# Denominators of the memory term from two bf16 halves in place of one f32 product

## The chip, the cores and the metric

The kernel runs on the 8 cores of one Trainium2 chip, each core with its own two sequences of the batch of 16 and no traffic between cores. The metric is device microseconds of the slowest core.

## The reference, cut to what matters

One layer: `x = x + attention(layernorm(x))`, then `x = x + ffn(layernorm(x))`. The change is in the "memory" half of the attention (4 heads of 256, D = 1024, S = 2048):

```python
sq = jax.nn.elu(q) + 1.0
A_mem = einsum('bhsd,hde->bhse', sq, mem) / (einsum('bhsd,hdo->bhso', sq, z) + 1e-06)
out = g * A_mem + (1.0 - g) * attn      # g = sigmoid(betas)
```

The second einsum is the denominator: for every token and head the sum over the 256 head elements of `sq * z`. The inputs hold `mem` and `z` of zeros, which the kernel does not use: it computes both products in full.

## The kernel before, in words

Nearly every product is an f32 one made from bf16 halves: `a = ah + al`, `b = bh + bl`, and the three products `ah*bh + ah*bl + al*bh` are summed in PSUM. A high half is a cast that ScalarE writes (`copy` to a bf16 tile), a low half is a subtract on VectorE (`f32 - high`). Four stages follow one another on every engine: setup (fold W2*W1 to one matrix, split the weights), projection (q, k, v and the memory term), attention, tail (output projection, second layernorm, folded ffn).

The projection takes the tokens in 8 blocks `n` of 512. In a block TensorE makes 24 tiles `i` of 128x512 (0 to 7 are q, 8 to 15 k, 16 to 23 v), each of 24 matmuls (8 chunks times 3 products) at L765, into bank `T % 4` with `T = 24n + i`. A tile `T + 4` may start when VectorE has read tile `T` (`bank_free`). Every engine has its own program, and the order of each is written out by hand; what joins them is a semaphore per kind of step.

For a q tile (`i < 8`) ScalarE casts the tile to its high half (L632) and takes exp to `eb` (L637); VectorE subtracts for the low half (L682), clips `eb` (L691), makes `sqf = elu(q) + 1` (L694), and multiplies by the column of `z`: for even `i` into `zb` (L701), for odd `i` adding to it (L706). So after an odd `i`, `zb` (f32, two buffers by head) holds `sq * z` summed over the two 128-row halves of head `h = i // 2`. One tile later ScalarE casts `sqf` (`sq_hi`, L612) and VectorE subtracts (`sq_lo`, L653) to `sqhl`.

`a_mem(a)`, with `a = 4n + h`, 32 of them in the kernel, follows on TensorE after the tiles 3, 5, 7 and 9 of a block: 12 bf16 matmuls of `memhl` by `sqhl` (L736) into banks 4 and 5, then the denominator: `onesf` (128x128 of ones, f32) by `zb`, f32 128x512, into bank 6 (L743), which sums `zb` over the partitions and puts the sum on all of them. Its semaphore is `pe_am`. Then ScalarE adds 1e-6 to `denb` (`den_copy`, L619), VectorE inverts it (L659) and forms the two outputs (L665, `am_out`), and GpSimd stores them (`store_am`, L787). ScalarE and VectorE run `den_copy` and `am_out` at the head of tiles 4, 6, 8 and 10. In the same tiles the two helpers `stat_pe` (L284) and `stat_copy` (L294) spread the statistics of the next block, and from tile 8 on VectorE and ScalarE normalise the next block (`ln_sub`, `ln_hi`, `ln_lo`, L225 to L242).

Helpers record the line of the instruction inside them. `onesf` is also used at the ends of setup and of attention blocks (L493 to L525, L1096 to L1105), which stay.

Of the kernel before, what the change touches and what calls it, by code (L numbers as in the profile page):

```python
# [7 lines left out]
BF16 = mybir.dt.bfloat16  # L8
AF = mybir.ActivationFunctionType
OP = mybir.AluOpType  # L10
# [16 lines left out]
def _build_nc():  # L27
# [55 lines left out]
    cmb = sb(es, "cmb", 128, BF16)  # L83
    onesf = sb(es, "onesf", 128)
    invd = sb(es, "invd", 128)
    boT = sb(es, "boT", NCH)
    b2T = sb(es, "b2T", NCH)
    beT = sb(es, "beT", NCH)
# [61 lines left out]
    act_sqh = sem("act_sqh")  # L150
    dve_sql = sem("dve_sql")
    dve_t = sem("dve_t")
    pe_am = sem("pe_am")
    act_den = sem("act_den")
    dve_am = sem("dve_am")
# [374 lines left out]
    def setup_gpsimd(e):  # L530
        e.memset(small[:, 0:1], EPS).then_inc(pool_ones, 1)
        e.memset(small[:, 1:2], 1e-6).then_inc(pool_ones, 1)
        e.memset(onesf[:], 1.0).then_inc(pool_ones, 1)
        e.memset(invd[:], 1.0 / D).then_inc(pool_ones, 1)
        store_m(e, 0)
        for k in range(24, 32):
            e.wait_ge(dve_wsl, k + 1)
            e.dma_start(out=wo_s[:, :, k - 24, :],
                        in_=wost[:].rearrange("p (a d) -> p a d", a=2)
                        ).then_inc(st_wo, 16)  # L540
        store_m(e, 1)
# [19 lines left out]
    sqf = [sb(e2, f"sqf{i}", 512) for i in range(2)]  # L561
    sqhl = [sb(e2, f"sqhl{i}", 1024, BF16) for i in range(4)]
    zb = [sb(e2, f"zb{i}", 512) for i in range(2)]
    denb = sb(e2, "denb", 512)
    amb = [sb(e2, f"amb{i}", 512) for i in range(4)]

# [39 lines left out]
    def proj_scalar(e):  # L606
        def sq_hi(n, i):
            u, h = 8 * n + i, i // 2
            e.wait_ge(dve_sq, u + 1)
            if 4 * n + h >= 2:  # L610
                e.wait_ge(pe_am, 4 * n + h - 1)
            e.copy(sqhl[2 * (h % 2) + i % 2][:, 0:512],  # L612
                   sqf[i % 2][:]).then_inc(act_sqh, 1)

        def den_copy(a):
            e.wait_ge(pe_am, a + 1)
            if a >= 1:
                e.wait_ge(dve_am, 2 * a)
            e.activation(denb[:], pb[6][:], AF.Identity, bias=small[:, 1:2]  # L619
                         ).then_inc(act_den, 1)  # L620

        for n in range(NBLK):
            for i in range(24):
                T = 24 * n + i
                if i in (4, 6):
                    den_copy(4 * n + i // 2 - 2)
                if i in (8, 10):
                    den_copy(4 * n + i // 2 - 2)
                e.wait_ge(pe_qkv, T + 1)
                if T >= 4:  # L630
                    e.wait_ge(st_qkv[T % 4], stored(T))
                e.copy(qst[T % 4][:, 0:512], pb[T % 4][:]).then_inc(act_hi, 1)  # L632
                if i < 8:
                    u = 8 * n + i
                    if u >= 2:
                        e.wait_ge(dve_sq, u - 1)
                    e.activation(eb[i % 2][:], pb[T % 4][:], AF.Exp  # L637
                                 ).then_inc(act_e, 1)
                if i in (3, 6) and n + 1 < NBLK:
                    stat_copy(e, n + 1, i // 6, pb[7])  # L640
                if 1 <= i <= 8:
                    sq_hi(n, i - 1)
                if 8 <= i < 16 and n + 1 < NBLK:
                    ln_hi(e, n + 1, i - 8, lnr[(n + 1) % 2])
                if i == 21 and n + 2 < NBLK:
                    stat_sd(e, n + 2)

    def proj_vector(e):
        def sq_lo(n, i):
            u, h = 8 * n + i, i // 2  # L650
            e.wait_ge(act_sqh, u + 1)
            t = sqhl[2 * (h % 2) + i % 2]
            e.tensor_tensor(t[:, 512:1024], sqf[i % 2][:], t[:, 0:512],  # L653
                            op=OP.subtract).then_inc(dve_sql, 1)

        def am_out(a):
            h = a % 4
            e.wait_ge(act_den, a + 1)
            e.reciprocal(denb[:], denb[:]).then_inc(dve_rz, 1)  # L659
            e.wait_ge(dve_rz, a + 1)  # L660
            for c in range(2):
                k = 2 * (a % 2) + c
                if a >= 2:
                    e.wait_ge(st_am[k], 16 * (a // 2))
                e.scalar_tensor_tensor(amb[k][:], pb[4 + c][:],  # L665
                                       gt[:, h:h + 1], denb[:],
                                       op0=OP.mult, op1=OP.mult
                                       ).then_inc(dve_am, 1)

        for n in range(NBLK):  # L670
            for i in range(24):
                T = 24 * n + i
                u = 8 * n + i
                if i in (4, 6):
                    am_out(4 * n + i // 2 - 2)
                if i in (8, 10):
                    am_out(4 * n + i // 2 - 2)
                if i < 8:
                    e.wait_ge(act_e, u + 1)
                else:  # L680
                    e.wait_ge(act_hi, T + 1)
                e.tensor_tensor(qst[T % 4][:, 512:1024], pb[T % 4][:],  # L682
                                qst[T % 4][:, 0:512], op=OP.subtract
                                ).then_inc(dve_lo, 1)
                if T == 0:
                    e.wait_ge(st_wo, 16 * 8)
                    for k in range(8):
                        e.wait_ge(st_m[k], 32)
                if i < 8:
                    h, a = i // 2, 4 * n + i // 2  # L690
                    e.tensor_scalar(eb[i % 2][:], eb[i % 2][:], 1.0, None,  # L691
                                    op0=OP.min).then_inc(dve_e, 1)
                    e.wait_ge(dve_e, u + 1)
                    e.scalar_tensor_tensor(sqf[i % 2][:], pb[T % 4][:], 0.0,  # L694
                                           eb[i % 2][:], op0=OP.max,
                                           op1=OP.add).then_inc(dve_sq, 1)
                    e.wait_ge(dve_sq, u + 1)
                    if i % 2 == 0:
                        if a >= 2:
                            e.wait_ge(pe_am, a - 1)  # L700
                        e.tensor_scalar(zb[h % 2][:], sqf[0][:],  # L701
                                        zT[:, 2 * h:2 * h + 1], None,
                                        op0=OP.mult).then_inc(dve_t, 1)
                    else:
                        e.wait_ge(dve_t, u)
                        e.scalar_tensor_tensor(zb[h % 2][:], sqf[1][:],  # L706
                                               zT[:, 2 * h + 1:2 * h + 2],
                                               zb[h % 2][:], op0=OP.mult,
                                               op1=OP.add).then_inc(dve_t, 1)
                if 1 <= i <= 8:  # L710
                    sq_lo(n, i - 1)
                if n + 1 < NBLK:
                    if 8 <= i < 16:
                        ln_sub(e, n + 1, i - 8, lnr[(n + 1) % 2])
                    if 9 <= i < 17:
                        ln_lo(e, n + 1, i - 9, lnr[(n + 1) % 2])
                if n + 2 < NBLK:
                    if 17 <= i < 21:
                        stat_tile(e, 4 * (n + 2) + i - 17)
                    if i == 22:  # L720
                        stat_rs(e, n + 2)

    def proj_tensor(e):
        def a_mem(a):
            h = a % 4
            e.wait_ge(dve_sql, 2 * a + 2)
            if a == 0:
                e.wait_ge(dve_be, 1)
                e.wait_ge(dve_m, 15)
            if a >= 1:  # L730
                e.wait_ge(dve_am, 2 * a)
            for c in range(2):
                for k in range(2):
                    for p in range(3):
                        o = (p // 2) * 2048 + (2 * h + k) * 256 + c * 128
                        inst = e.matmul(  # L736
                            pb[4 + c][:], memhl[:, o:o + 128],
                            sqhl[2 * (h % 2) + k][:, (p % 2) * 512:
                                                  (p % 2) * 512 + 512],
                            start=(k == 0 and p == 0),  # L740
                            stop=(k == 1 and p == 2))
            e.wait_ge(dve_t, 2 * a + 2)
            e.matmul(pb[6][:], onesf[:], zb[h % 2][:], start=True,  # L743
                     stop=True).then_inc(pe_am, 1)

        for n in range(NBLK):
            lnt = lnr[n % 2]
# [737 lines left out]
```

## Time and profile before

| what | us |
|---|---|
| median of the 3 runs shown | 3454.31 |
| the 3 runs | 3035.23, 3454.31, 3604.91 |
| the profiled execution's own time | 3049.88 |
| its span, slowest core (core 6) | 3048.3 |
| spans of its 8 cores | 3021.1 to 3048.3 |

The profile shows one execution on its slowest core, so durations and waits below belong to the 3049.88 us, not to the median. Besides the span, 1.6 us of that time lie around it. PE is TensorE's matmul side, PEld its weight loads, DVE VectorE, ACT ScalarE, POOL GpSimd, SP the queue of SyncE. A matmul's duration in a row runs from its start until its end has left the array, so that neighbours overlap; what one costs TensorE is the distance between starts, which the chain of waits shows.

### The profile page before, as it was taken

Reading aid. Unit: us, or ns where it says so; the run is one execution under the profiler, and the core shown is the slowest. Engines: PE = TensorE matmul, PEld = TensorE weight load, DVE = VectorE, ACT = ScalarE, POOL = GpSimd, SP = SyncE. Lnnn points to the kernel's source line nnn. Section 1 sums busy time; section 2 is a strip of 40 time slices with the busy share of each in tenths; the row PEclk is TensorE's granted clock in tenths of the full one; section 3 lists DMA queues with packets and bytes.
Section 4 is the critical chain, followed back from the end, with each engine's and each line's share of the span. In section 5 each row is a group of like instructions: output and inputs, shape, how many; then the busy total and the mean of one; then the engine's idle time right before and its main releaser. Section 6 shows DMA issues by size and latency. Waiting matters only on the chain.

```text
span 3048.3 us, 45116 instructions; the slowest of 8 cores (3021.1 to 3048.3 us)
## 1 busy us (share of the span) xinstructions
PE 2993.2 (98%) x14704; PEld 1454.3 (48%) x14704; DVE 1748.6 (57%) x2540; ACT 1025.2 (34%) x1861; POOL 966.6 (32%) x992
## 2 busy tenths in 40 slices
PE   8989999999999999999999999999998999999998
PEld 3444444444444444444455555555554444444443
DVE  5556664636364645535288888888887343323332
ACT  3334431222222221212166666666664111101110
POOL 0000022121212121121146667656767332223221
PEclk8899999999999999999999999999999999999999
DMA  7777833132323232212442333223324322222101
GB/s 209 200 222 198 239 110 113 65 109 70 107 69 108 71 109 80 90 59 67 155 141 70 108 101 133 76 90 119 117 93 127 99 83 77 77 80 76 52 18 49
DMA packets 102646, 322.91 MB, mean 106 GB/s; under 512 B 14864, under 2 KB 16144, under 8 KB 96016
## 3 DMA queue, kind: packets, MB, share of 16 engines
q1 hardware_dynamic: 73360, 227.73, 24.4%
q0 software_dynamic: 29056, 92.30, 8.9%
q8 instruction: 121, 1.98, 0.3%
q14 instruction: 109, 0.89, 0.1%
HBM read 210.93 MB, written 109.05 MB: 105 GB/s over the span
## 4 chain that ended last, share of the span: by engine, by line
PE 95%; DVE 1%; issue 1%; POOL 1%; DMA 0%; ACT 0%; SPq 0%; DVEq 0%; ACTq 0%; POOLq 0%
PE pb L765 33%; PE pb L1046 11%; PE pb L515 11%; PE pb L1083 11%; PE pb L1317 11%; PE pb L1337 11%; PE pb L736 3%; PE pb L1063 1%; PE pb L1105 1%; PE pb L743 1%; PE pb L1096 1%; POOL ssac L1390 1%; DVE pring L1011 1%; DMA w1f<-w 0%; PE pb L1026 0%
## 5 line engine op out<-in xcount | busy, mean ns | idle before, releaser
L765 PE MATMUL pb<-ln,ra 128*128 128x512 bf16 x2560 | 644.4, 380 | 0.0
L1124 POOL TENSOR_TENSOR psr<-psr,sring 128x512 f32<-128x512 f32 (+3 forms) x288 | 351.4, 1220 | 206.5 <-ACT sring L948 196.2
L682 DVE TENSOR_TENSOR qst<-pb,qst 128x512 bf16<-128x512 f32 x192 | 132.7, 691 | 484.9 <-ACT qst L632 336.7
L765 PEld LDWEIGHTS pb<-ln,ra 128*128 128x128 bf16 x2560 | 251.2, 98 | 310.9 <-issue 21.0
L515 PE MATMUL pb<-w2hl,w1hl 128*128 128x512 bf16 x1536 | 359.6, 401 | 21.1 <-DVE w2hl L437 20.4
L632 ACT CAST qst<-pb 128x512 bf16<-128x512 f32 x192 | 112.6, 586 | 687.6 <-PE pb L765 687.6
L765 PE MATMUL pb<-rb,ln 128*128 128x512 bf16 x1536 | 332.8, 379 | 0.0
L1011 DVE TENSOR_TENSOR pring<-sring,pring 128x512 bf16<-128x512 f32 (+1 forms) x320 | 319.9, 1000 | 0.0
L798 POOL DMA_DIRECT2D qk_s<-qst x128 | 88.1, 688 | 654.9 <-DVE qst L682 654.9
L1337 PE MATMUL pb<-ln,rb 128*128 128x512 bf16 x1344 | 293.5, 379 | 0.0
L515 PEld LDWEIGHTS pb<-w2hl,w1hl 128*128 128x128 bf16 x1536 | 156.2, 102 | 223.6 <-issue 103.7
L765 PEld LDWEIGHTS pb<-rb,ln 128*128 128x128 bf16 x1536 | 150.3, 98 | 181.2
L971 DVE TENSOR_TENSOR mxr<-pb,mxr 128x512 f32<-128x512 f32 (+3 forms) x288 | 171.5, 595 | 103.9 <-ACT sring L935 102.9
L935 ACT COPY sring<-pb 128x512 f32<-128x512 f32 (+1 forms) x320 | 166.8, 521 | 177.9 <-PE pb L1046 81.6
L1083 PE MATMUL pb<-pring,rb 128*128 128x512 bf16 (+2 forms) x960 | 204.7, 351 | 5.8 <-DVE pring L1011 4.9
L1337 PEld LDWEIGHTS pb<-ln,rb 128*128 128x128 bf16 x1344 | 131.5, 98 | 163.3 <-issue 8.0
L946 ACT ACTIVATE pring<-sring 128x512 bf16<-128x512 f32 (+1 forms) x320 | 182.2, 569 | 76.7 <-DVE sring L997 69.1
L1083 PE MATMUL pb<-pring,ra 128*128 128x512 bf16 (+2 forms) x960 | 204.8, 350 | 0.5 <-DVE pring L1011 0.5
L1046 PE MATMUL pb<-rb 128*128 128x512 bf16 (+2 forms) x960 | 205.1, 350 | 0.0
L1046 PE MATMUL pb<-ra 128*128 128x512 bf16 (+2 forms) x960 | 201.1, 349 | 0.2 <-DVE mxr L971 0.2
L765 PE MATMUL pb<-ln,rb 128*128 128x512 bf16 x512 | 194.0, 379 | 0.0
L997 DVE TENSOR_TENSOR sring<-sring,pb 128x512 f32<-128x512 f32 (+1 forms) x320 | 190.2, 594 | 0.0
(120 smaller groups left out, 3710.4 us busy)
## 6 DMA issues: line engine op xcount, KB each, us to landing
w1f<-w SPq DMA_DIRECT2D x64, 512.0 KB, 4.0
qk_s<-qst POOLq DMA_DIRECT2D x128, 256.0 KB, 2.5
w2f<-w2t SPq DMA_DIRECT2D x64, 256.0 KB, 4.4
xnat<-x SPq DMA_DIRECT2D x32, 512.0 KB, 4.3
xT<-xt SPq DMA_DIRECT2D x64, 256.0 KB, 8.1
am_s<-amb POOLq DMA_DIRECT2D x64, 256.0 KB, 4.0
v_s<-qst POOLq DMA_DIRECT2D x128, 128.0 KB, 2.4
ra<-qk_s SPq DMA_DIRECT2D x16, 1024.0 KB, 12.0
```

Of the source, the lines that this page charges most:

```text
L515: inst = e.matmul(pb[it][:], a_, b_, start=(c == 0 and p == 0), stop=(c == NI - 1 and p == 2))
L765: inst = e.matmul(pb[T % 4][:], st_, mv_, start=(c == 0 and p == 0), stop=(c == NCH - 1 and p == 2))
L935: e.copy(sl(g, c0), pb[g % 3][:, c0:512]).then_inc(act_s, 1)
L946: e.activation(pl(g, 0, c0), sl(g, c0), AF.Exp).then_inc(act_ph, 1)
L971: e.tensor_tensor(mx[:, c0:512], pb[g % 3][:, c0:512], mx[:, c0:512], op=OP.max).then_inc(dve_mx, 1)
L997: e.tensor_tensor(sl(g, c0), sl(g, c0), pb[(3, 7)[n % 2]][:, c0:512], op=OP.subtract).then_inc(dve_sub, 1)
L1011: e.tensor_tensor(pl(g, 1, c0), sl(g, c0), pl(g, 0, c0), op=OP.subtract).then_inc(dve_pl, 1)
L1046: inst = e.matmul(pb[g % 3][:, c0:512], reg[:, ko:ko + 128], reg[:, qo + c0:qo + 512], start=(c == 0 and p == 0), stop=(c == 1 and p == 2 ...
L1083: inst = e.matmul(pb[4 + c][:, c0:512], reg[:, vo:vo + 128], pl(g, p % 2, c0), start=(i == 0 and p == 0), stop=(g == LAST[n] and p == 2))
L1124: e.tensor_tensor(ps[:, c0:512], ps[:, c0:512], sl(g, c0), op=OP.add).then_inc(pool_sum, 1)
L1317: inst = e.matmul(bank[:], ra[:, so:so + 128], reg[:, mo:mo + 512], start=(c == 0 and p == 0), stop=(c == NCH - 1 and p == 2))
L1337: inst = e.matmul(bank[:], rb[:, so:so + 128], ln_tile(n, p % 2, c), start=(c == 0 and p == 0), stop=(c == NCH - 1 and p == 2))
```

## The change

The f32 product of L743 gives way to two bf16 products. ScalarE casts `zb` to a high half (`z_hi`), VectorE subtracts for the low half (`z_lo`), both into one new tile `zhl` (bf16, 128x1024), in the steps `i` = 2, 4, 6, 8 of a block, one tile after `zb` is complete and behind `sq_hi` and `sq_lo` of the same step. TensorE multiplies `onesw` (128x128 of ones in bf16, a new memset on GpSimd) by the two halves into the same bank 6. `z_hi(a)` waits for `zb` to be complete, and for the product before (`pe_am >= a`), as `zhl` is single. TensorE's wait for `dve_t` becomes one for `dve_zl`.

```diff
+    onesw = sb(es, "onesw", 128, BF16)
...
         e.memset(invd[:], 1.0 / D).then_inc(pool_ones, 1)
+        e.memset(onesw[:], 1.0).then_inc(pool_ones, 1)
...
+    zhl = sb(e2, "zhl", 1024, BF16)
...
+        def z_hi(a):
+            e.wait_ge(dve_t, 2 * a + 2)
+            if a >= 1:
+                e.wait_ge(pe_am, a)
+            e.copy(zhl[:, 0:512], zb[a % 2][:]).then_inc(act_zh, 1)
...
                 if 1 <= i <= 8:
                     sq_hi(n, i - 1)
+                if i in (2, 4, 6, 8):
+                    z_hi(4 * n + i // 2 - 1)
...
+        def z_lo(a):
+            e.wait_ge(act_zh, a + 1)
+            e.tensor_tensor(zhl[:, 512:1024], zb[a % 2][:],
+                            zhl[:, 0:512], op=OP.subtract
+                            ).then_inc(dve_zl, 1)
...
                 if 1 <= i <= 8:
                     sq_lo(n, i - 1)
+                if i in (2, 4, 6, 8):
+                    z_lo(4 * n + i // 2 - 1)
...
-            e.wait_ge(dve_t, 2 * a + 2)
-            e.matmul(pb[6][:], onesf[:], zb[h % 2][:], start=True,
-                     stop=True).then_inc(pe_am, 1)
+            if a == 0:
+                e.wait_ge(pool_ones, 5)
+            e.wait_ge(dve_zl, a + 1)
+            for p in range(2):
+                inst = e.matmul(pb[6][:], onesw[:],
+                                zhl[:, p * 512:p * 512 + 512],
+                                start=(p == 0), stop=(p == 1))
+            inst.then_inc(pe_am, 1)
```

## Rows read from the trace of the kernel before

**Rows 1.** The page of core 6: span, TensorE's share, the chain that ended last

```profile
span 3048.3 us, 45116 instructions; the slowest of 8 cores (3021.1 to 3048.3 us)
PE 2993.2 (98%) x14704; PEld 1454.3 (48%) x14704; DVE 1748.6 (57%) x2540; ACT 1025.2 (34%) x1861; POOL 966.6 (32%) x992
PE 95%; DVE 1%; issue 1%; POOL 1%; DMA 0%; ACT 0%; SPq 0%; DVEq 0%; ACTq 0%; POOLq 0%
```

**Rows 2.** Cores: span and mean granted clock; the fastest, the slowest, the lowest clock

```profile
core 2: 3021.1 us, clock 0.991
...
core 6: 3048.3 us, clock 0.984
core 7: 3047.3 us, clock 0.983
```

**Rows 3.** Projection stage: span, busy PE, PEld, DVE, ACT, POOL, clock, DMA, GB/s

```profile
400.00:1440.00 1040.00, 1040.00 (x4811) 479.09 (x4810) 555.81 (x774) 248.72 (x425) 199.47 (x296) 1.00 0.27 85
```

**Rows 4.** Waits of PE from 380 to 1460 us: total, times, longest

```profile
PE pb L525 <- DVE mst L426: 4.9, 1, 4.9
```

**Rows 5.** The line L743: durations of one (ns), first and last start, form

```profile
L743 PE MATMUL pb<-zb,onesf x64: 592/592/593, 416.6 to 1436.8; 128*128 128x512 f32 x64
```

**Rows 6.** Chain of waits, block 3: start, us, what

```profile
843.33 5.18 PE pb L765 x24
848.51 2.59 PE pb L736 x12
851.10 0.86 PE pb L743 x2
851.96 10.36 PE pb L765 x48
```

**Rows 7.** The lines of the two halves of sqf, which have the new operations' shapes

```profile
L612 ACT CAST sqhl<-sqf x64: 618/620/642, 403.9 to 1429.4; 128x512 bf16<-128x512 f32 x64
...
L653 DVE TENSOR_TENSOR sqhl<-sqf,sqhl x64: 671/682/686, 406.8 to 1430.2; 128x512 bf16<-128x512 f32 x64
```

**Rows 8.** Timeline of block 3: start, us, engine, line; in brackets idle time before it

```profile
829.75 0.62 ACT L612 CAST sqhl<-sqf 128x512 bf16<-128x512 f32 x1
...
832.36 0.68 DVE L653 TENSOR_TENSOR sqhl<-sqf,sqhl 128x512 bf16<-128x512 f32 x1
833.43 2.47 PEld L736 LDWEIGHTS pb<-sqhl,memhl 128*128 128x128 bf16 x12
...
833.96 0.59 ACT L632 CAST qst<-pb 128x512 bf16<-128x512 f32 x1 [3.59 <-PE pb L765]
...
835.14 0.69 DVE L682 TENSOR_TENSOR qst<-pb,qst 128x512 bf16<-128x512 f32 x1 [2.10 <-ACT eb L637]
...
836.02 0.41 PEld L743 LDWEIGHTS pb<-zb,onesf 128*128 128x128 f32 x2
...
846.27 0.67 DVE L653 TENSOR_TENSOR sqhl<-sqf,sqhl 128x512 bf16<-128x512 f32 x1
848.13 2.47 PEld L736 LDWEIGHTS pb<-sqhl,memhl 128*128 128x128 bf16 x12
...
849.84 0.69 DVE L682 TENSOR_TENSOR qst<-pb,qst 128x512 bf16<-128x512 f32 x1 [2.91 <-ACT eb L637]
...
858.47 0.69 DVE L682 TENSOR_TENSOR qst<-pb,qst 128x512 bf16<-128x512 f32 x1 [0.41 <-ACT eb L637]
858.72 0.64 ACT L612 CAST sqhl<-sqf 128x512 bf16<-128x512 f32 x1
...
860.98 0.67 DVE L653 TENSOR_TENSOR sqhl<-sqf,sqhl 128x512 bf16<-128x512 f32 x1
861.94 2.47 PEld L736 LDWEIGHTS pb<-sqhl,memhl 128*128 128x128 bf16 x12
...
863.65 0.69 DVE L682 TENSOR_TENSOR qst<-pb,qst 128x512 bf16<-128x512 f32 x1 [2.00 <-ACT eb L637]
...
872.39 0.68 DVE L653 TENSOR_TENSOR sqhl<-sqf,sqhl 128x512 bf16<-128x512 f32 x1
...
875.75 2.47 PEld L736 LDWEIGHTS pb<-sqhl,memhl 128*128 128x128 bf16 x12
```

**Rows 9.** GpSimd at the start: the memset of ones, and its next wait (total, times, longest)

```profile
1.12 0.20 POOL L533 MEMSET onesf<- 128x128 f32 x1
...
POOL wo_s L538 <- DVE wost L479: 159.5, 7, 101.4
```

**Rows 10.** Waits of PE from 1440 us to the end: the one for VectorE

```profile
PE pb L1083 <- DVE pring L1011: 5.4, 7, 1.4
```

More of the change, by code:

```diff
@@ L152, in _build_nc @@
     dve_t = sem("dve_t")
+    act_zh = sem("act_zh")
+    dve_zl = sem("dve_zl")
     pe_am = sem("pe_am")
```

## The prediction

> **What bounds the kernel now.** I read the page first. TensorE is busy for 2993.2 of 3048.3 us, and the chain that ended last lies on it for 95% [rows 1]. A share over the whole span can hide a stage with another limit, so I cut out the projection, the one stage that the change touches: from 400 to 1440 us TensorE is busy for 1040.00 of 1040.00 us at a granted clock of 1.00, VectorE for 555.81 and ScalarE for 248.72 [rows 3]. The list of waits says the same from the other side: between 380 and 1460 us TensorE waits once, 4.9 us for the end of setup, and never inside the stage [rows 4]. So here every microsecond of TensorE's stream is a microsecond of the kernel, and work on the other engines is free until it makes TensorE wait. No core waits for another, and all eight run the same program, so what one core saves they all save.
>
> **What is removed.** 32 f32 products; the trace has each as two records, 64 in all, 592 ns by duration [rows 5]. Durations of neighbours overlap, so I take the price from the chain of waits. There the 12 bf16 matmuls of L736 take 2.59 us, 0.216 each, then L743 takes 0.86, and the next tile starts at 851.96, which is 851.10 + 0.86 with nothing between [rows 6]. One f32 record thus holds TensorE for 0.43 us, twice a bf16 matmul with 512 columns. Removed: 32 x 0.86 = 27.5 us.
>
> **What is added on TensorE.** Per product two bf16 matmuls 128x512 with full 128-column weights, the shape of L736 and L765: 2 x 0.216 = 0.43 us. 24 of them in a tile take 5.18 us with their weight loads [rows 6], so the loads are hidden, and a change of weights costs nothing. Added: 32 x 0.43 = 13.8 us. Net 32 x (0.86 - 0.43) = 13.7 us saved. The count of records stays 64 for 64, so nothing is won or lost per instruction. TensorE's granted clock in the stage is 1.00, its upper level of 2.4 GHz, and it has no idle time there that could change that.
>
> **What is added elsewhere.** The trace of before has no `z_hi` and no `z_lo`, but it has their twins, same engine, operation, shape and types, f32 and bf16 in SBUF: L612 at 620 ns and L653 at 682 ns [rows 7]. ScalarE gets 32 x 0.62 = 19.8 us, VectorE 32 x 0.68 = 21.8 us, beside 791 and 484 us of idle time in the stage [rows 3]. Both are the kind of operation that stands right ahead of them, so I count no table load for the cast. What matters is where they fall. `z_lo` comes last in VectorE's steps 2, 4, 6 and 8:
>
> - In step 2 VectorE ends `sq_lo` at 833.04 (832.36 + 0.68) and is then idle for 2.10 us until ScalarE's exp of the next tile. In step 4 it ends at 846.94 with 2.91 us idle behind it, in step 6 at 861.65 with 2.00 [rows 8]. A subtract of 0.68 fits into each; the tile behind it starts when it did before. In step 8 it ends at 873.07, and `z_lo` pushes the first normalising step of the next block by 0.7 us, which has until the end of the block.
> - ScalarE runs `z_hi` behind `sq_hi`, which ends at 830.37 and at 859.36; 0.62 us later the half is there, at 831.0 and 860.0, before VectorE has even finished `sq_lo` (833.04, 861.65). ScalarE's next work in step 3 starts at 833.96 after 3.59 us idle [rows 8]. So `z_lo` does not wait for it. The input of `z_hi`, `zb` of the odd tile, was finished a whole tile earlier, and its wait for `pe_am >= a` asks for a product that `den_copy`, ahead of it in ScalarE's program in steps 4, 6 and 8, has asked for already, and in step 2 for one of the block before.
>
> **The wait that TensorE gets.** `dve_zl` in place of `dve_t`. `z_lo(a)` should end at about 833.7, 847.6, 862.3 and 873.8. TensorE needs it behind the 12 matmuls of L736. The first weight load of L743 stood at 836.02; for the others I add 2.59 to the first load of L736 (848.13, 861.94, 875.75): 850.72, 864.53, 878.34 [rows 8]. Slack 2.3, 3.1, 2.2 and 4.6 us. If this cover were gone, the whole queue of projection tiles on TensorE stands behind the wait.
>
> A thinner place is the old wait of L736 for `sq_lo`: its first weight load comes 0.39, 1.19, 0.29 and 2.68 us after `sq_lo` ends [rows 8]. `z_lo` comes after `sq_lo` and takes nothing of that. But TensorE now comes 0.43 us earlier out of the product before. VectorE follows it, since in step 6 it was idle for 0.41 us before its first instruction, waiting for exp [rows 8]; that idle time goes nearly to nothing and the chain moves up by about 0.41. So 0.02 of the 0.29 us are lost, and TensorE still does not wait. If VectorE did not follow at all, TensorE would wait 0.43 - 0.29 = 0.14 us once per block, 1.1 us in 8 blocks.
>
> For a wait that I have overlooked the bound from above is the nearest row in which TensorE does wait for VectorE, in attention: 5.4 us in 7 waits, 0.77 each [rows 10]; on all 32 products 24.7 us, that is 3060.9 us. From below the bound is nothing: TensorE has no idle time in the stage that could go besides the passes. I take nothing, as the nearest rows, those of this stage, have no wait.
>
> **Start.** The memset of `onesw` is one more of 0.20 us or less ahead of waits of GpSimd that sum to 159.5 us [rows 9]: nothing. GpSimd's and SyncE's queues in the stage are not changed: no DMA is added or moved.
>
> **After the stage.** Attention and tail start with TensorE's last projection tile and have TensorE as their bound too [rows 1]; their loads are released by counts of TensorE's tiles, so they move up together by 13.7 us. Nothing in them is tied to a fixed time.
>
> **The sum.** 3049.88 - 13.7 = 3036.2 us, 0.45% less. Of the three runs shown the profiled execution is near the lowest (3035.23); the median, 3454.31, is 1.133 times its time. My number is for an execution like the profiled one. In one like the median the same passes would weigh the same share, 3454.31 x 0.9955 = 3438.8. A measurement of this kernel can tell about 2% from no change, so 0.45% is "the same".
>
> **Rivals.**
>
> A, *part of it is given back*. VectorE does not follow TensorE, or a few of the waits cost some tenths: 1.1 us by the thin place above, up to 13.7 if each of the 32 products waits 0.43. Midway, 3043. For it: slack of 0.29 and 0.39 us. Against: 64 of 64 old waits cost nothing, and the new one has over 2 us.
>
> B, *slower: the new halves get ahead of `sq_lo`*. If the pair of 0.62 + 0.68 = 1.30 us stood on the way to `sq_lo` of the same step (an order of execution other than the one read from the code, or `zb` coming late and ScalarE blocked in front of VectorE), L736 would wait 1.30 - 0.39 = 0.91, 1.30 - 1.19 = 0.11 and 1.30 - 0.29 = 1.01 us in a block, 16.2 in 8 blocks. Minus 13.7, that is 2.5 us slower: 3052.4. It decides from 1.7 us of waiting in a block (13.7 / 8). Against it: both come behind `sq_hi` and `sq_lo` in their programs, into idle times of 2.00 us and more.
>
> C, *nothing of it is seen*: the clock of the slowest core differs more between executions than the change is worth. Within this one execution the same program took 3021.1 us at a clock of 0.991 and 3048.3 at 0.984 [rows 2], 27.2 us, twice the saving. If the slowest core has core 2's luck, 3021.1 + 1.6 - 13.7 = 3009.0; if it has the same again in the other direction, 3036.2 + 27.2 = 3063.4.
>
> D, *the clock is held lower for the whole execution*. Something makes two of the three runs shown 1.138 and 1.188 times the lowest; no row here shows what. Such an execution of the changed kernel would be near 3438.8, and no faster or slower against its like. This profile speaks against it as the normal case: the lowest mean granted clock of its eight cores is 0.983 [rows 2]. The Trainium skill ("TensorE: Matmul & The Clock Gate", Part 1) says that a current limit takes a die to 13/16 of the clock soon after a third core on it starts dense matmuls, and for as long as they last. By that rule the saving would be 13.7 x 16/13 = 16.9 us of a much longer time, an estimate from that page. This trace does not agree: eight cores run dense matmuls for 3 ms at 0.983 or more.
>
> E, *the change does not do what it says*: two bf16 records with new weights might cost more than 0.216 each behind one another. L736 and L765 change weights with every matmul and have 0.216, so I give this almost nothing; it would end at 3049.9.
>
> **How the numbers follow.** The forecast (3036.2, its own range with the spread of C at 3021 to 3051) has 0.74, A 0.06, B 0.03, C beyond that own range 0.05, D 0.11, E 0.01. The range takes in the forecast, A, B, E and what C and the bound of an overlooked wait reach: 3012 to 3061. It leaves out D and the far ends of C. Over 2% faster would be below 2989, four times the saving: 0.02. Over 2% slower, against an execution of the same kind, would need 75 us of new waits, 2.3 us in each product: 0.02. Within 2%: 0.96.
>
> **What would show it right or wrong.** Right: the line of the new matmuls has 64 bf16 records, and the chain of waits gives 0.43 us for a pair where it had 0.86; TensorE busy for all of the projection; no wait of TensorE for `zhl` or `sqhl` in the list; L736 of one block to L736 of the next closer by 1.7 us; `z_hi` near 0.62 and `z_lo` near 0.68 us; VectorE's idle time in step 6 down from 0.41 to near nothing. Wrong: a wait of TensorE for `zhl` over 0.1 us (A or B), a longer VectorE chain ahead of `sq_lo` (B), a pair that takes more than 0.45 us (E), or a stage after it whose waits grow by what the projection saved.

## The result, and the profile after

The changed kernel takes 3028.74 us (median of 8 runs) against 3040.11 before (8 runs on the same chip). The ratio is 0.9962 with a 95% interval of 0.9953 to 0.9972, that is 11.6 us less, between 8.5 and 14.3. The forecast was 13.7 us (0.9955), which lies inside that interval: this measurement alone does not tell 11.6 from 13.7. As a time it was 3036.2 us, since it started from the profiled execution (3049.88) and not from the median of the eight. Ratios here leave out disturbed runs, in which the cores of one die show a lower granted clock: such runs had made the median of the first three runs 3454.31.

First the page of the changed kernel (slowest core, core 3), which answers to [rows 1], and its fastest, slowest and a middle core, which answer to [rows 2]:

```profile
span 3026.4 us, 45277 instructions; the slowest of 8 cores (3001.5 to 3026.4 us)
PE 2967.7 (98%) x14704; PEld 1445.9 (48%) x14704; DVE 1768.3 (58%) x2572; ACT 1042.1 (34%) x1893; POOL 965.5 (32%) x993
```

```profile
core 3: 3026.4 us, clock 0.988
core 4: 3010.0 us, clock 0.993
...
core 7: 3001.5 us, clock 0.995
```

The slowest cores' spans differ by 21.9 us (3048.3 and 3026.4), nearly twice the measured effect, but the slowest core now had a clock of 0.988 where it had 0.984. The spans of two single executions would have told a wrong size. TensorE's count of matmuls is the same, VectorE and ScalarE have 32 more each, GpSimd one.

The stage itself can be read exactly, since its clock is 1.00. The windows view of the projection (columns as in [rows 3]; the window is shorter, as the stage is), and then the new matmuls (to be held against [rows 5]):

```profile
400.00:1425.00 1025.00, 1025.00 (x4801) 471.97 (x4800) 564.97 (x792) 260.59 (x448) 199.35 (x298) 1.00 0.29 87
```

```profile
L767 PE MATMUL pb<-zhl,onesw x64: 379/379/379, 395.0 to 1401.8; 128*128 128x512 bf16 x64
```

TensorE is still busy without a gap, and its list of waits from 380 to 1450 us is empty. From the first to the last of these records it is 1401.8 - 395.0 = 1006.8 us, against 1436.8 - 416.6 = 1020.2 in [rows 5]: 13.4 us less, with the last of the 64 records not yet counted. The chain of waits shows where, in block 3 (start, us, what; compare [rows 6]):

```profile
834.74 2.59 PE pb L757 x12
837.33 0.43 PE pb L767 x2
837.76 10.36 PE pb L791 x48
```

0.43 us for the pair where the f32 product had 0.86. The new operations have their twins' durations [rows 7], and around the third head they lie like this (timeline):

```profile
L624 ACT CAST zhl<-zb x32: 621/630/643, 388.9 to 1395.4; 128x512 bf16<-128x512 f32 x32
```

```profile
L671 DVE TENSOR_TENSOR zhl<-zb,zhl x32: 676/680/684, 391.6 to 1396.4; 128x512 bf16<-128x512 f32 x32
```

```profile
830.90 0.69 DVE L701 TENSOR_TENSOR qst<-pb,qst 128x512 bf16<-128x512 f32 x1
...
833.40 0.67 DVE L666 TENSOR_TENSOR sqhl<-sqf,sqhl 128x512 bf16<-128x512 f32 x1
834.00 0.68 DVE L671 TENSOR_TENSOR zhl<-zb,zhl 128x512 bf16<-128x512 f32 x1
834.37 2.47 PEld L757 LDWEIGHTS pb<-sqhl,memhl 128*128 128x128 bf16 x12
...
836.96 0.31 PEld L767 LDWEIGHTS pb<-zhl,onesw 128*128 128x128 bf16 x2
```

The 0.41 us that VectorE idled at the head of step 6 [rows 8] are gone: TensorE's gain has used them up (L701 carries no bracket with idle time any more). `sq_lo` ends at 834.07, 0.30 us ahead of TensorE's first weight load (0.29 before), and `z_lo` at 834.68, 2.28 ahead of its own use (2.2 forecast).

So the stage gave 13.6 us (13.4 and the 0.2 of the last record), and the kernel 11.6. In the list of TensorE's waits in attention and tail, one line grew by more than 0.3 us: its wait for `dcol`, the scale of an attention block (before, then after: total, times, longest):

```profile
PE pb L1105 <- DVE dcol L982: 1.3, 3, 0.9
```

```profile
PE pb L1131 <- DVE dcol L1008: 3.7, 7, 0.9
```

That is 2.4 us, in a stage whose code is the same. (The one wait for the end of setup, 4.9 us in [rows 4], is 6.6 here; in the two kernels of experiment 8 it is 4.1 with the change and 5.9 without it, so it does not go with the change.) The experiments take it up.

### The profile page after: what moved, and what is told of

Same layout as the page of the kernel before. It is cut to its first block, busy times and chain, and to the rows that moved or that the text cites. A ratio compares the mean times of both kernels' runs of the same rounds, so it can differ in the third digit from the quotient of the medians.

```text
span 3026.4 us, 45277 instructions; the slowest of 8 cores (3001.5 to 3026.4 us)
## 1 busy us (share of the span) xinstructions
PE 2967.7 (98%) x14704; PEld 1445.9 (48%) x14704; DVE 1768.3 (58%) x2572; ACT 1042.1 (34%) x1893; POOL 965.5 (32%) x993
## 4 chain that ended last, share of the span: by engine, by line
PE 91%; DVE 3%; DMA 2%; issue 2%; ACT 1%; POOL 1%; SPq 0%; DVEq 0%; ACTq 0%; POOLq 0%
PE pb L791 33%; PE pb L1363 11%; PE pb L1343 11%; PE pb L1072 10%; PE pb L1109 10%; PE pb L518 8%; PE pb L757 3%; DMA wo_s<-wost 2%; DVE pring L1037 1%; PE pb L1089 1%; PE pb L1131 1%; DVE sring L1023 1%; POOL ssac L1416 1%; PE pb L1122 1%; DVE mxr L997 0%
## 5 line engine op out<-in xcount | busy, mean ns | idle before, releaser
L701 DVE TENSOR_TENSOR qst<-pb,qst 128x512 bf16<-128x512 f32 x192 | 132.4, 690 | 441.8 <-ACT qst L643 314.8
L518 PE MATMUL pb<-w2hl,w1hl 128*128 128x512 bf16 x1536 | 336.2, 382 | 20.6 <-DVE w2hl L440 19.9
```

What stands on the lines that cost most here:

```text
L518: inst = e.matmul(pb[it][:], a_, b_, start=(c == 0 and p == 0), stop=(c == NI - 1 and p == 2))
```

## Experiments

**1. What an f32 product costs.** The kernel before with the product three times over.

```diff
-            e.matmul(pb[6][:], onesf[:], zb[h % 2][:], start=True,
-                     stop=True).then_inc(pe_am, 1)
+            for r in range(3):
+                inst = e.matmul(pb[6][:], onesf[:], zb[h % 2][:],
+                                start=True, stop=True)
+            inst.then_inc(pe_am, 1)
```

> The kernel before with the f32 product of the denominator made three times over into the same bank. Theory S (the stage is TensorE's stream alone, an f32 product of 512 columns holds it for 0.86 us): 32 x 2 x 0.86 = 55.0 us more than before, ratio 1.0181, and no wait of TensorE in the projection. Rival R (only part of a product's stream shows in the total, the rest is given back to waits of other stages): clearly less, 45 us or under.

Ratio 1.018 (1.016 to 1.0199). TensorE has no wait in the stage, and its records there, on the slowest core, are:

```profile
L744 PE MATMUL pb<-zb,onesf x192: 592/592/593, 393.4 to 1468.6; 128*128 128x512 f32 x192
```

1075.2 us from first to last, 1020.2 before: 55.0 us for 64 more products, 0.86 each. Price and carry-over into the total are as theory S has them; rival R falls.

**2. What the new work and the new wait cost.** The changed kernel with the old f32 product.

```diff
             e.wait_ge(dve_zl, a + 1)
-            for p in range(2):
-                inst = e.matmul(pb[6][:], onesw[:],
-                                zhl[:, p * 512:p * 512 + 512],
-                                start=(p == 0), stop=(p == 1))
-            inst.then_inc(pe_am, 1)
+            e.matmul(pb[6][:], onesf[:], zb[h % 2][:], start=True,
+                     stop=True).then_inc(pe_am, 1)
```

> The changed kernel with its new cast, its new subtract and its new wait, but with the old f32 product in place of the bf16 pair. It leaves out nothing; the halves are not read. Theory S: 0 us against before, ratio 1.000, as the 32 casts and 32 subtracts lie in idle times. Rival W (the new work and the new wait cost what is missing between the forecast 13.7 us and the measured 11.5): 2 us slower than before, ratio 1.0007.

Ratio 1.0012 (0.9999 to 1.0025).

```profile
L766 PE MATMUL pb<-zb,onesf x64: 592/592/593, 398.4 to 1418.6; 128*128 128x512 f32 x64
```

```profile
PE pb L1128 <- DVE dcol L1005: 3.5, 6, 0.9
```

1020.2 us in the stage, as before to a tenth: there the casts, subtracts and the wait are free. But the wait for `dcol` is the long one. So the new work does cost some 2 us, but not in the stage where it stands. Both theories were half right: S about the place, W about the size. The ratio alone does not decide it, as its interval holds 1.0000 and 1.0007; experiment 6 has a sharper reading.

**3. One pass less.** The changed kernel without the product of the low half.

```diff
-            for p in range(2):
-                inst = e.matmul(pb[6][:], onesw[:],
-                                zhl[:, p * 512:p * 512 + 512],
-                                start=(p == 0), stop=(p == 1))
-            inst.then_inc(pe_am, 1)
+            e.matmul(pb[6][:], onesw[:], zhl[:, 0:512],
+                     start=True, stop=True).then_inc(pe_am, 1)
```

> The changed kernel without the product of the low half: this leaves out the low halves of the denominators. Theory S: another 32 x 0.216 = 6.9 us off, 20.6 us less than before, ratio 0.9932. Rival V (VectorE's chain is now the bound at the product of the third head, where it had 0.29 us left): the last 0.22 us per product come back as waits of TensorE for sqhl in each block, about 0.2 us x 8 x 2, so 3 us of the 6.9 are lost, ratio 0.9943.

Ratio 0.9931 (0.9913 to 0.995), expected 0.9932 by S and 0.9943 by V; the interval holds both, the trace decides. TensorE has no wait in the stage, and

```profile
L766 PE MATMUL pb<-zhl,onesw x32: 379/379/380, 392.0 to 1392.1; 128*128 128x512 bf16 x32
```

gives 1000.1 us, 6.7 less than the changed kernel's 1006.8, where 32 passes of 0.216 are 6.9. The 0.2 us that are missing lie in one place, the third head of the sixth block, where the chain of waits has

```profile
1093.08 10.36 PE pb L788 x48
1103.44 0.08 issue
1103.51 2.75 PE pb L757 x12
```

10.36 + 0.08 + 2.75 = 13.19 us for the 48 matmuls and the 12 behind them, where it is 10.36 + 2.59 = 12.95 elsewhere. VectorE's thin place gives way once in 32 products, by 0.24 us. V's mechanism is there, but its price of 3 us falls.

**4. The halves ahead of those of sqf** (rival B of the prediction).

```diff
+                if i in (2, 4, 6, 8):
+                    z_hi(4 * n + i // 2 - 1)
                 if 1 <= i <= 8:
                     sq_hi(n, i - 1)
-                if i in (2, 4, 6, 8):
-                    z_hi(4 * n + i // 2 - 1)
...
+                if i in (2, 4, 6, 8):
+                    z_lo(4 * n + i // 2 - 1)
                 if 1 <= i <= 8:
                     sq_lo(n, i - 1)
-                if i in (2, 4, 6, 8):
-                    z_lo(4 * n + i // 2 - 1)
```

> The changed kernel with the two halves of zb ahead of those of sqf in the same steps, on both engines. My rival B priced this at 16.2 us against the changed kernel (1.30 us in the way of sq_lo, minus the slack). Theory S now: cast and subtract overlap on their two engines, so only the subtract's 0.61 us stands ahead of sq_lo; TensorE waits 0.61 - 0.39 = 0.22 us at the first head and 0.61 - 0.30 = 0.31 us at the third, 0.53 us in a block, 4.2 us in 8 blocks over the changed kernel: 9.5 us less than before, ratio 0.9969. If B's price holds: 2.5 us slower than before, ratio 1.0008.

Ratio 0.9981 (0.9968 to 0.9995). TensorE's records and, in the list of waits of the stage, its new lines:

```profile
L767 PE MATMUL pb<-zhl,onesw x64: 378/379/380, 394.9 to 1407.0; 128*128 128x512 bf16 x64
```

```profile
PE pb L757 <- issue: 1.1, 6, 0.2
PE pb L757 <- DVE sqhl L666: 1.0, 4, 0.5
```

1012.1 us, 5.3 more than the changed kernel: 0.66 us in a block, where the slacks gave 0.53 and rival B 2.03. (The list has only 2.1 us of it, as it counts from the modelled end of the matmul before and leaves gaps under 0.15 us out; the distances between starts count all.) The order of the two calls in each step is worth 5 us of the stage's 13.6. B had the mechanism and three times its size: it laid cast and subtract end to end, though they run on two engines and the cast is done long before VectorE asks for it (around the third head of block 3 it ends at 833.55, and VectorE's subtract starts at 835.16).

**5. What a bf16 pair costs.** The changed kernel with the pair three times over.

```diff
-            for p in range(2):
-                inst = e.matmul(pb[6][:], onesw[:],
-                                zhl[:, p * 512:p * 512 + 512],
-                                start=(p == 0), stop=(p == 1))
+            for r in range(3):
+                for p in range(2):
+                    inst = e.matmul(pb[6][:], onesw[:],
+                                    zhl[:, p * 512:p * 512 + 512],
+                                    start=(p == 0), stop=(p == 1))
```

> The changed kernel with the bf16 pair made three times over. Theory S: 32 x 2 x 0.43 = 27.6 us more than the changed kernel, 13.9 us more than before, ratio 1.0046. Rival P (the pair is dearer than 0.43 us in a row, since it changes weights): each extra pair 0.6 us and more, 25 us over before, ratio 1.008.

Ratio 1.0047 (1.0028 to 1.0066). Core 1:

```profile
L768 PE MATMUL pb<-zhl,onesw x192: 379/379/379, 393.4 to 1427.8; 128*128 128x512 bf16 x192
```

1034.4 us, 27.6 more for 64 more pairs, 0.43 each. Rival P, and with it rival E of the prediction, falls.

**6. The changed kernel again.**

> The changed kernel once more, in five rounds on one chip with the others. Theory S: 13.7 us less than before, ratio 0.9955, if the 2.2 us missing in the first measurement (0.9962) are scatter of the slowest core. Rival W (something in the kernel costs 2 us): 0.9962 again with an interval that leaves 0.9955 out.

Ratio 0.9972 (0.9946 to 0.9997). Inconclusive: the interval holds 0.9955 and 0.9962. Much of the scatter is that of the clock of the slowest core. A straight line through the spans of all cores of a kernel's runs (those that enter the ratio) against their clocks, read at a clock of 0.990, is sharper: the kernel before comes to 3026.6, 3026.2 and 3027.4 us in three sets of runs, the changed one to 3016.2 (first measurement) and 3015.4 (this set), the kernel of experiment 2 to 3028.7, with an error below 1 us each. In the set that has both, 3026.2 and 3015.4, the change brings 10.8 us; in the set of experiment 2, 3026.6 and 3028.7, the work without the shorter product costs 2.1. The missing part is real, and has about the size of the longer wait for `dcol`.

**7. One tile later: without the cover.**

```diff
-                if i in (2, 4, 6, 8):
+                if i in (3, 5, 7, 9):
                     z_hi(4 * n + i // 2 - 1)
...
-                if i in (2, 4, 6, 8):
+                if i in (3, 5, 7, 9):
                     z_lo(4 * n + i // 2 - 1)
```

> The changed kernel with both halves of zb made one tile later (steps 3, 5, 7, 9), behind that tile's own work on VectorE: the cover of the new wait is gone. Theory S: z_lo ends 3.1 us after TensorE wants it for the first three heads (by the rows of before: 839.1 against 836.02, 853.8 against 850.72, 867.6 against 864.53) and in time for the fourth; 8 x 9.3 = 74 us of waits for zhl, 61 us more than before, ratio 1.020. Rival L (slack elsewhere takes it up, as TensorE's queue is refilled): under half of that, ratio below 1.008.

Ratio 1.0269 (1.0252 to 1.0285): slower still than S had it. The wait, on the slowest core (core 0), and then two windows of it (columns as in [rows 3]):

```profile
PE pb L767 <- DVE zhl L671: 69.0, 24, 3.2
```

```profile
600.00:700.00 100.00, 97.10 (x447) 44.57 (x454) 45.58 (x72) 22.92 (x38) 19.73 (x29) 1.00 0.30 98
850.60:854.00 3.40, 3.38 (x11) 1.37 (x12) 1.84 (x1) 0.69 (x1) 0.00 (x0) 0.67 0.00 0
```

24 waits of 2.9 us, where I had expected 24 of 3.1: three heads per block and none at the fourth, as worked out. One of them stands ahead of the first product; the other 23 sum to 66.2 us on core 0 and 66.0 on core 2. But from first to last product the stage is longer than the changed kernel's by 99 us on core 0 and 89 on core 2. In the 3.4 us after the wait that ends at 850.6 TensorE's granted clock is 0.67, a mixture of its two levels, while from 600 to 700, where it ran without a stop until the wait at the very end, it is 1.00. The same view from the first to the last product, core 0 and then core 2, and the first 300 us of core 2:

```profile
396.20:1501.90 1105.70, 1033.88 (x4620) 468.94 (x4715) 563.86 (x785) 258.05 (x444) 195.75 (x292) 0.97 0.24 79
396.95:1493.00 1096.05, 1030.02 (x4714) 466.97 (x4715) 563.79 (x785) 258.24 (x444) 195.84 (x292) 0.98 0.24 80
390.00:690.00 300.00, 281.53 (x1316) 128.85 (x1314) 157.23 (x224) 74.03 (x127) 54.51 (x81) 1.00 0.26 86
```

A mean clock of 0.97 over 1105.7 us is some 33 us lost, and 0.98 over 1096.05 some 22: with the waits 99 and 88, which is what the stage grew by. So the stops cost 35 to 50% more than their idle time here, by the clock behind them. Not every stop is followed by a lower clock: the first six on core 2 (390 to 690 us) left it at 1.00. Rival L falls.

**8. Why attention waits.** The timelines of the two kernels, side by side. In the 6th attention block of the kernel before (core 6) VectorE multiplies `dcol`, 128x4 elements, and GpSimd's add begins just behind it:

```profile
1718.68 0.23 DVE L982 TENSOR_SCALAR dcol<-dcol,gt 128x4 f32<-128x4 f32 x1 [0.17 <-DVE dcol L978]
1718.81 1.27 POOL L1124 TENSOR_TENSOR psr<-psr,sring 128x512 f32<-128x512 f32 x1 [1.93 <-ACT sring L948]
```

In the changed kernel GpSimd is first, and the same multiply takes 1.06 us:

```profile
1686.76 1.26 POOL L1150 TENSOR_TENSOR psr<-psr,sring 128x512 f32<-128x512 f32 x1 [1.94 <-ACT sring L974]
1686.99 1.06 DVE L1008 TENSOR_SCALAR dcol<-dcol,gt 128x4 f32<-128x4 f32 x1 [0.18 <-DVE dcol L1004]
...
1688.19 0.68 PE L1131 MATMUL pb<-idnf,dcol 128*128 128x128 f32 x4 [0.89 <-DVE dcol L1008]
```

It ends at 1688.05, 0.03 us after GpSimd's add (1688.02), so it was held for as long as the add ran. The same happens in the 26th block, on all eight cores, in every kernel of experiments 2 to 7, and in neither block on any core of the kernel before and of experiment 1. The Trainium skill ("SBUF — State Buffer", Who interferes with whom) has the mechanism: a `tensor_scalar` of VectorE can enter a mode that uses two ports, in which it wants the same pair of ports as GpSimd, and whoever issues first holds it for its whole instruction. The trace agrees: 0.23 us where VectorE is first, 1.06 where GpSimd is.

What turned the order round is 0.35 us of VectorE's time, just ahead of the multiply. In the 6th block VectorE's idle time before the maximum (`mxr`) is longer by 0.36 us (before, then after); in the 26th, where the multiply itself otherwise waits for 0.18, it stands right before the multiply:

```profile
1717.73 0.69 DVE L971 TENSOR_TENSOR mxr<-pb,mxr 128x512 f32<-128x512 f32 x1 [0.30 <-ACT sring L935]
```

```profile
1686.03 0.69 DVE L997 TENSOR_TENSOR mxr<-pb,mxr 128x512 f32<-128x512 f32 x1 [0.66 <-ACT sring L961]
...
2211.72 1.27 POOL L1150 TENSOR_TENSOR psr<-psr,sring 128x512 f32<-128x512 f32 x1 [1.93 <-ACT sring L974]
2211.96 1.06 DVE L1008 TENSOR_SCALAR dcol<-dcol,gt 128x4 f32<-128x4 f32 x1 [0.53 <-DVE dcol L1004]
```

The trace also records the instructions of VectorE's program that only wait. Below is the time from one of them to the next where two follow one another, by their place in the program (counted from 1):

```
place modulo 128 = 59 (kernel before, core 3, 12 pairs):
103 106 421 421 421 421 421 421 438 455 456 458 ns
all other places: median 69 ns, 97% under 150 ns
```

So VectorE pauses for 0.35 us once in 128 instructions (10 of the 12 pairs at that place show it). The change adds 32 subtracts and 32 waits ahead of attention: 64, half a period. Place 59 now falls within a few instructions of the multiply in these two blocks (the multiplies are at 3008 and 4668, that is 64 and 60 modulo 128; before they were at 2944 and 4604, 0 and 124). The test moves the places and nothing else, by 64 waits that are long fulfilled:

```diff
+                if i == 12:
+                    for r in range(8):
+                        e.wait_ge(dve_cb, 2)
                 if n + 2 < NBLK:
                     if 17 <= i < 21:
                         stat_tile(e, 4 * (n + 2) + i - 17)
```

On the changed kernel:

> The changed kernel with 64 instructions more in VectorE's program, all of them waits that are long fulfilled (for dve_cb, 8 in a row in step 12 of each block of the projection, where VectorE has idle time). It leaves out nothing. Theory F (VectorE pauses about 0.35 us at every 128th instruction of its program; the change adds 64 instructions ahead of attention and so moves the pauses by half a period, and in two attention blocks, the 6th and the 26th, one now falls ahead of the small multiply of dcol, which then comes behind GpSimd's add and is held by it for 0.83 us; TensorE waits for it): with 128 instructions added in all the pauses fall as before. The two long multiplies of 1.06 us are gone, TensorE's wait for dcol is back from 3.7 us in 7 waits to about 1.3 us in 3, and the kernel takes 2.3 us less than the changed one, ratio to before 0.9955. Rival G (the collisions come from the shifted SBUF addresses or from the times at which attention starts): they stay, 3.5 us of waits for dcol, ratio 0.9963.

Ratio 0.9955 (0.9937 to 0.9973). The wait for `dcol` and the 6th block:

```profile
PE pb L1134 <- DVE dcol L1011: 1.3, 3, 0.9
```

```profile
1682.29 0.23 DVE L1011 TENSOR_SCALAR dcol<-dcol,gt 128x4 f32<-128x4 f32 x1 [0.18 <-DVE dcol L1007]
1682.41 1.27 POOL L1153 TENSOR_TENSOR psr<-psr,sring 128x512 f32<-128x512 f32 x1 [1.93 <-ACT sring L977]
```

On the kernel before:

> The kernel before with the same 64 fulfilled waits on VectorE and nothing else. Theory F: the two long multiplies of 1.06 us in the 6th and 26th attention block come up in a kernel without the change, TensorE's wait for dcol goes from 1.3 to about 3.5 us, 2.3 us slower than before, ratio 1.0008. Rival G: no long multiplies there, 1.3 us, ratio 1.0000.

Ratio 1.0004 (0.9987 to 1.0022), which tells nothing; the trace does:

```profile
PE pb L1108 <- DVE dcol L985: 3.9, 8, 0.9
```

```profile
1695.79 1.26 POOL L1127 TENSOR_TENSOR psr<-psr,sring 128x512 f32<-128x512 f32 x1 [1.93 <-ACT sring L951]
1696.02 1.06 DVE L985 TENSOR_SCALAR dcol<-dcol,gt 128x4 f32<-128x4 f32 x1 [0.18 <-DVE dcol L981]
```

It works both ways, on all eight cores: 64 fulfilled waits take the long multiplies out of the changed kernel and bring them into the one before. Read at a clock of 0.990 the first comes to 3013.8 us, 13.6 less than before in the same set of runs (3027.4), and the second to 3029.9, 2.5 more. Theory F holds; rival G (SBUF addresses, the time at which attention starts) falls, as both kernels keep theirs. Why VectorE pauses there is not shown.

**9. A version from it.** The changed kernel with pairs also for the sums of the second layernorm (`shl`, `vhl`: cast on ScalarE, subtract on VectorE ahead of tile 0 or 5; `invw` is 1/1024 in bf16), without and with the 64 waits. Of its edit only the product of the mean is shown.

```diff
...
-                    e.matmul(pb[4][:], invd[:], sacc[:], start=True, stop=True
-                             ).then_inc(pe_mean, 1)
+                    e.wait_ge(dve_sl, m + 1)
+                    for p in range(2):
+                        inst = e.matmul(pb[4][:], invw[:],
+                                        shl[:, p * 512:p * 512 + 512],
+                                        start=(p == 0), stop=(p == 1))
+                    inst.then_inc(pe_mean, 1)
...
```

> The changed kernel with the same exchange at the second layernorm: the 8 products of the mean and 6 of the 8 of the variance (not those of the first and last block, where TensorE waits for the sums already) are made from bf16 halves. Theory S: 14 x 0.43 = 6.0 us off the changed kernel, 19.7 us less than before, ratio 0.9935. Rival K (the mean's sum is ready so late that cast and subtract, 1.3 us, do not fit ahead of TensorE, which waits for them): up to 8 x 1 us back, so 0 to 2 us slower than the changed kernel, ratio 0.9955 to 0.9962.

> The version that the runs point to: bf16 pairs for the denominators and for 14 products of the second layernorm, plus the 64 fulfilled waits. Theories S and F together: 13.7 + 6.0 = 19.7 us less than before, ratio 0.9935. If the waits on VectorE bring nothing: 17.4 us less, 0.9943.

Ratios 0.9927 (0.9911 to 0.9943) and 0.9946 (0.9927 to 0.9965). Neither kernel makes TensorE wait for the new halves, so rival K falls, and both are faster than before by more than their intervals; the first is faster than the changed kernel too. Their intervals overlap and both hold the 0.9935 that was expected. At a clock of 0.990 they come to 3008.2 and 3008.6 us, that is 18.0 and 18.8 less than the kernel before in their own sets, where 19.7 was expected of each: the times cannot tell the 2 us of the 64 waits here. The lists of waits can (without, then with them):

```profile
PE pb L1137 <- DVE dcol L1014: 3.6, 6, 0.9
```

```profile
PE pb L1140 <- DVE dcol L1017: 1.3, 3, 0.9
```

## Why the prediction held, and where it did not

- *What bounds the kernel*: held. What was put on or taken off TensorE's stream in the projection came out in the stage to a tenth of a microsecond in experiments 1 and 5, and to 0.2 in experiment 3.
- *Removed and added on TensorE*, 0.86 and 0.43 us: held, measured by repetition; 13.6 us in the stage where the sum has 13.7.
- *Added elsewhere*, *the wait that TensorE gets* and *the thinner place*: held in the stage. 0.30 us of slack stayed of 0.29 in block 3, as VectorE moved up with TensorE.
- *After the stage*: this step failed, by 2.4 us. It says that attention and tail "move up together by 13.7 us. Nothing in them is tied to a fixed time". That looked at times and counts of tiles, and not at the order of two engines within 0.13 us of each other, which the added instructions turned round in two blocks. The sum was 2 us too high for that reason; with the places moved back the ratio was 0.9955, and 13.6 us at equal clock. The prediction did name the sign of it, a later stage whose waits grow, but gave it neither a cause nor a price.
- *Rival A* came true in its result, part of it given back, and not in its place: not at the wait of TensorE in the projection.
- *Rival B*: mechanism right, price too high: 5.3 us measured for 16.2.
- *Rival C*: half right. The slowest core's clock does move single spans by more than the change is worth, but repeated runs still told the change.
- *Start*: nothing seen, as forecast.
- *Rival D*: its lower clock is real, but the prediction's "This trace does not agree" read too much into the rows, as it assumed that the eight cores run at the same time.

The windows of the profiled execution of experiment 9's first kernel show when that clock falls (core 7, then core 4 of the same die; each core's time counts from its own first instruction):

```profile
20.00:1540.00 1520.00, 1512.18 (x5823) 638.08 (x5821) 747.30 (x1025) 383.41 (x599) 192.09 (x285) 0.81 0.34 107
1560.00:3200.00 1640.00, 1621.41 (x8545) 831.35 (x8544) 1000.38 (x1525) 655.70 (x1294) 766.82 (x685) 1.00 0.27 93
```

```profile
20.00:1700.00 1680.00, 1664.29 (x8022) 787.18 (x8020) 1004.14 (x1413) 559.55 (x948) 356.40 (x448) 1.00 0.39 122
1720.00:3200.00 1480.00, 1472.55 (x6406) 699.52 (x6405) 769.21 (x1135) 470.70 (x925) 584.66 (x518) 0.81 0.22 73
```

The first half of one core and the last half of the other are at 0.81, which is 13/16. This fits cores 4 and 5 having started some 1.7 ms ahead of 6 and 7, and a clock that is lower only while all four run. The trace of before has the same on a small scale: core 6 has 0.81 from 20 to 140 us and core 4 from 2910 to 3030, and 1.00 the other way round. So how far the cores of a die overlap would set this part of the time, in either kernel. No trace holds the cores' common time, so this is a reading that fits the rows and not a shown cause.

## What to carry to other kernels

Where one engine's stream has no gap, the price of an edit is the distance between starts in the chain of waits. Two bf16 products (0.43 us) in place of an f32 one (0.86) pay even though both halves have to be made, as long as the halves come behind what TensorE wants first: a change of order alone cost 5 us here, one tile of lateness 89 to 99. Look for the rest of a gain in stages whose code did not change, by comparing the lists of waits line by line. For effects below half a per cent, distances inside a stage and spans at equal clock say more than medians.

## What the runs showed of the hardware that I had not expected

- VectorE pauses about 0.35 us once in 128 instructions of its program (421 ns where 69 are usual, in 10 of the 12 pairs that could show it on one core), waits counted. The place of the pauses moves with every instruction added before them.
- A multiply of 128x4 f32 elements by VectorE takes 0.23 us, and 1.06 when GpSimd's 128x512 add has begun 0.23 us before it; begun 0.12 us after it, the add holds nothing up.
- 23 stops of TensorE of 2.9 us each, 66 us, made the stage longer by 89 to 99 us: the granted clock was 0.67 in the 3.4 us behind one of them, and 0.97 to 0.98 in the mean of the stage. Stops of up to 0.5 us (experiment 4) showed no such thing: the granted clock from 395 to 1407 us stayed at 1.00.
- The granted clock has a third level, 0.81: 1.5 ms at the head of core 7's trace and at the end of core 4's in one execution, 0.1 ms in another. It fits an overlap of the cores of one die.
